# Normalised tokens kept turned in DRAM: attention loads them turned instead of transposing them on TensorE

## The chip, the cores and the metric

One NeuronCore of a Trainium2 chip runs the whole program. Its engines are TensorE (PE; its weight loads are shown as PEld), VectorE (DVE), ScalarE (ACT), GpSimd (POOL) and SyncE (SP), which issues transfers; sixteen DMA engines carry the transfers of all queues. The metric is the time of one execution in microseconds (us), the median of several runs.

## The reference

The input is x, 8 batches of 512 tokens with 128 features. xn is the layer norm of x. The output is x + attention(xn) + ffn(xn), where ffn adds a shared expert, three of 31 routed experts and xn itself.

```python
xn = _layernorm(x, axis=-1)
q, k, v = (hidden @ W).reshape(B, S, 16, 64)          # of xn, for Wq, Wk, Wv
scores = einsum('bqhd,bkhd->bhqk', q, k) / 8 + position_bias
ctx = einsum('bhqk,bkhd->bqhd', softmax(scores), v).reshape(B, S, 1024)
attention = ctx @ Wo
shared = gelu(xn @ ws1 + bs1) @ ws2 + bs2
routed = sum over the top 3 of softmax(xn @ Wr + br) of gate * expert_e(xn)
out = x + attention + (shared + routed + xn)
```

## The kernel before

**Stages.** A prologue normalises all 4096 tokens, computes router logits and the shared expert for each batch c of 0 to 7 and prepares batch 0's first query and key pair. Attention then runs for batches 0 and 1, with the routing arithmetic and the scatter of tokens to expert slots beside it; the routed experts follow; then attention for batches 2 to 7, with the gathering of expert outputs on POOL beside it.

**Attention.** A batch has 8 head pairs hp, and a pair 8 score tiles k (step m = 8 hp + k) of 128 queries by 512 keys. In a step PE computes a score tile in two products (L1143, L1144), DVE adds the position bias and takes the minimum (L662), ACT takes the exponential (L847), and three steps later PE transposes it (L1060) and ACT copies the transposed tile out of PSUM (L821). Between these stand the products of the next pairs' queries (`project_queries`, L987 to L989) and keys, the products with the values (`attend_half`, L1080) and the output product (`mix`, L1091). Each engine runs its own list in program order and waits on semaphores; the order is written out by hand in the `attend` function of each engine.

**Turned tokens in attention.** All projections need the batch's tokens turned, features on the partitions, split into a high and a low part (`xnT`). The next batch's are made in step m = 52 (`TOKENS_AT`: hp = 6, k = 4). SP has loaded the tokens into `xs` long before (`load_tokens`, L318 to L320). PE transposes the four 128 by 128 tiles into a PSUM bank (`turn_tokens`, L1037 to L1042). ACT, after the exponential of step 52, a copy of a turned tile and a cast of keys (L814), copies the bank to the high part (`high_tokens`, L804). DVE, after its L662 of step 53, subtracts for the low part (`low_tokens`, L494). Two steps on, at k = 6, PE's query product for the next batch's first pair waits for that (L1193). The step occurs seven times, for batches 1 to 7; batch 0's turned tokens come from the prologue (L916 and L735, which read SBUF).

**Prologue.** For each batch c PE transposes the tokens (L1006), ACT copies the bank to `xnT_pro[c % 2]` (L913), and PE multiplies that with the router weights (L1016) and the shared expert's first weights (L1018). ACT applies the Gelu (L923), PE multiplies again (L1035), ACT adds the bias (L931). DVE takes the top three logits (L739 to L752). ACT also splits the weights (L936) and casts the first queries and keys (L809, L814). Before its first exponential ACT waits until the normalised tokens and all eight shared outputs are stored (L937, L938), since attention's tiles lie in the same buffer; DVE waits for the stored tokens (L762).

**SP's queue in the prologue.** After the input and the first four bias strips SP waits for the normalisation, stores the normalised tokens in two halves (L311), loads strips 4 to 7, and then for each c waits for a shared output, stores it (L315) and loads one more strip (L305). After that it loads batch 1's tokens (L320) and sends sixteen zero fills of the expert slots (L339). POOL fetches tokens for the scatter (L403) once the tokens are stored.

```python
            for a in range(2):
                sp.dma_start(xn_dram[a * NT // 2:(a + 1) * NT // 2].rearrange("t p d -> p t d"), xn_half[a]).then_inc(xn_stored, 16)
            load_strips(4, 8)
            for c in range(B):
                sp.wait_ge(shared_done, c + 1)
                sp.dma_start(shared_dram[c], shared_pro[c]).then_inc(shared_stored, 16)
                load_strips(B + c, B + c + 1)
```

Of the kernel before, what the change touches and what calls it, by code (L numbers as in the profile page):

```python
# [9 lines left out]
F32 = mybir.dt.float32  # L10
# [7 lines left out]
P = 128  # L18
B, S, D = 8, 512, 128
H, DH = 16, 64  # L20
HP = H // 2
QT = S // P
NT = B * QT
# [21 lines left out]
FREE = 8  # L45
# [6 lines left out]
def attention_moe(nc, x, Wq, Wk, Wv, Wo, table, ws1, bs1, ws2, bs2, expert_rows, Be2, Wr, br, onehot, out):  # L52
    ctx = ExitStack()
    with ctx:
        def sb(name, shape, dt=F32):
            return ctx.enter_context(nc.sbuf_tensor(name, shape, dt))

        def sem(name):
            return ctx.enter_context(nc.semaphore(name))


        bias_dram = nc.dram_tensor("bias_by_position", [H, REL + 1], F32)
        xn_dram = nc.dram_tensor("normalised", [NT, P, D], F32)
        shared_dram = nc.dram_tensor("shared_outputs", [B, D, S], F32)
        gates_dram = nc.dram_tensor("gates_by_expert", [B, E, S], F32)
# [5 lines left out]
        HIGH, LOW = range(2)  # L71
# [10 lines left out]
        ident = sb("ident", [P, P])  # L82
# [12 lines left out]

        xs = sb("xs", [P, QT, D])
        xnT = sb("xnT", [D, 2, S], F32R)

# [29 lines left out]
        score_bank, turn_bank, proj_bank, ctx_bank, att_bank = bank[0:2], bank[2:4], bank[4:6], bank[6], bank[7]  # L128
# [22 lines left out]
        def by_expert(words):  # L151
# [56 lines left out]

        xs_loaded, xs_turned, xnT_high, xnT_ready, shared_loaded, gates_loaded = map(sem, (
            "xs_loaded", "xs_turned", "xnT_high", "xnT_ready", "shared_loaded", "gates_loaded"))  # L210
        v_projected, v_ready = map(sem, ("v_projected", "v_ready"))
# [13 lines left out]
        def cnt(n):  # L225

            return n + FREE

        def dma(n):

            return 16 * (n + FREE)
# [32 lines left out]
        def head_start(eng, sems, by=FREE):  # L264
            for s in sems:
                eng.sem_inc(s, by)
# [23 lines left out]
        def _(sp):  # L290
# [12 lines left out]
            def load_strips(first, end):  # L303
                for h in range(first, end):
                    sp.dma_start(strip[:, h, :], bass.AP(bias_dram, h * (REL + 1), [[1, P], [1, STRIP]])).then_inc(strips_loaded[h // 2], 16)  # L305

            load_strips(0, 4)
            sp.wait_ge(even_ready, B // 2)
            sp.wait_ge(odd_ready, B // 2)
            for a in range(2):  # L310
                sp.dma_start(xn_dram[a * NT // 2:(a + 1) * NT // 2].rearrange("t p d -> p t d"), xn_half[a]).then_inc(xn_stored, 16)  # L311
            load_strips(4, 8)
            for c in range(B):
                sp.wait_ge(shared_done, c + 1)
                sp.dma_start(shared_dram[c], shared_pro[c]).then_inc(shared_stored, 16)  # L315
                load_strips(B + c, B + c + 1)

            def load_tokens(i):  # L318
                sp.wait_ge(xs_turned, cnt(i))
                sp.dma_start(xs[:, :, :], xn_dram[bass.ds(i * QT, QT)].rearrange("t p d -> p t d")).then_inc(xs_loaded, 16)  # L320

# [11 lines left out]

            sp.wait_ge(xn_stored, 32)
            load_tokens(1)
            sp.wait_ge(zeros_ready, 1)
# [144 lines left out]
        def _(dve):  # L481
            w = nc.vector
# [9 lines left out]
            def low_tokens(i):  # L492
                dve.wait_ge(xnT_high, cnt(i + 1))
                w.tensor_tensor(xnT[:, LOW, :], proj_bank[0][:, :], xnT[:, HIGH, :].bitcast(F32), ALU.subtract).then_inc(xnT_ready, 1)  # L494

# [302 lines left out]
        def _(act):  # L798
# [3 lines left out]
            def high_tokens(i):  # L802
                act.wait_ge(xs_turned, cnt(i + 1))
                a_.copy(xnT[:, HIGH, :], proj_bank[0][:, :]).then_inc(xnT_high, 1)  # L804

# [100 lines left out]
            for c in range(B + 2):  # L906
                if c < B:
                    act.wait_ge(pro_turned, c + 1)
                    if c >= 2:
                        act.wait_ge(hidden_ready, c - 1)  # L910
                    if c == 2:
                        act.wait_ge(xnT_ready, cnt(1))
                    a_.copy(xnT_pro[c % 2], bank[2 + c % 2][:, :]).then_inc(pro_copied, 1)  # L913
                if c == 0:
# [59 lines left out]
        def _(pe):  # L974
            T = nc.tensor
            head_start(pe, [xs_turned], FREE + 1)
            head_start(pe, [v_projected, q_projected, k_projected, scored, turned, attended, mixed, att_turned, shares_turned,
# [22 lines left out]
            for c in range(B + 2):  # L1000
# [27 lines left out]
                if c >= 2:  # L1028
# [6 lines left out]
                    T.matmul(bank[6 + c % 2][:, :], ws2_sb[:, :], hidden_pro[c % 2], start=True, stop=True).then_inc(shared_projected, 1)  # L1035

            def turn_tokens(i):  # L1037
                pe.wait_ge(xs_loaded, dma(i + 1))
                pe.wait_ge(shares_ready, cnt(HP * i - 2))
                for t in range(QT):  # L1040
                    last = T.transpose(proj_bank[0][:, t * P:(t + 1) * P], xs[:, t, :], ident[:, :])
                last.then_inc(xs_turned, 1)  # L1042

# [86 lines left out]
            def attend(i, first, last, early=False):  # L1130
                next_values = not last and not (early and not first)
                for m in range(SCORES):
# [39 lines left out]
                    if k == 3 and pair_after:  # L1172
# [5 lines left out]
                        project_keys(p + 1, (hp + 1) % HP)  # L1178
                    if not last and m == TOKENS_AT:
                        turn_tokens(i + 1)  # L1180
                    for j in range(V_BEFORE, V_COUNT):
# [114 lines left out]
```

## Time and profile before

| what | value |
|---|---|
| median of 3 runs | 1178.3 us (1175.91, 1178.3, 1179.98) |
| the profiled execution | 1172.24 us |
| its span in the profile | 1170.8 us |
| mean granted TensorE clock | 0.988 of full speed |
| PE busy | 1102.7 us, 94% of the span |
| DVE busy | 872.1 us, 74% |
| ACT busy | 874.7 us, 75% |
| POOL busy | 307.0 us, 26% |

Times in the profile count from the start of the span; 1.4 us of the profiled execution lie around it. An engine's busy time is the time in which it executes; the chain of work that ended last is followed back from the last instruction, at each step to what released it. An idle time that a row shows in brackets stands before that row's instruction, with what ended it. A busy PE is not PE at its peak, because matmuls overlap and their ends are modelled. PEclk is the granted TensorE clock as a share of 2.4 GHz.

### The profile page before, as it was taken

To read this page: it belongs to the slowest core of one execution; us is meant where nothing else is said; L and a number is where in the kernel's file an instruction comes from. 1 tells how busy PE (TensorE), PEld (TensorE's weight loads), DVE (VectorE), ACT (ScalarE), POOL (GpSimd) and SP (SyncE) were. 2 spreads that over 40 slices of the span, in tenths; PEclk is the share of its full clock that TensorE was granted. 3 is DMA by queue.
4 is the path that set the end of the run, shared out by engine and by line. 5 is a ranking of instruction groups with operands and counts; after the bars stand their busy time and mean duration, and the time that the engine had idled before them with its cause. 6 is when DMAs were issued, how large, how long until landed. Compare 5 with 4: busy or idle time off the path is not lost.

```text
span 1170.8 us, 22953 instructions
## 1 busy us (share of the span) xinstructions
PE 1102.7 (94%) x6997; PEld 789.4 (67%) x6997; DVE 872.1 (74%) x2723; ACT 874.7 (75%) x2022; POOL 307.0 (26%) x343
## 2 busy tenths in 40 slices
PE   2979999999989989999999999999999999999997
PEld 1546667777668866667677677767776677677764
DVE  5869987787745558877777777777777787777773
ACT  3747887788846667677788878877788788887884
POOL 1300677750011157771340025000700060002000
PEclk9979999999999989999999999999999999999999
DMA  6890112110267721110110001000100020000000
GB/s 219 300 347 1 46 60 91 67 41 6 65 225 208 216 83 48 48 49 13 39 37 1 1 21 55 1 1 22 54 2 1 2 68 8 1 2 21 1 1 10
DMA packets 67546, 72.61 MB, mean 62 GB/s; under 512 B 6449, under 2 KB 55376, under 8 KB 67184
## 3 DMA queue, kind: packets, MB, share of 16 engines
q1 hardware_dynamic: 36496, 35.56, 9.4%
q0 software_dynamic: 8224, 19.41, 5.5%
q10 hardware_dynamic: 22720, 16.32, 4.3%
q8 instruction: 55, 0.90, 0.3%
q14 instruction: 51, 0.42, 0.1%
HBM read 41.34 MB, written 29.93 MB: 61 GB/s over the span
## 4 chain that ended last, share of the span: by engine, by line
PE 80%; DVE 8%; issue 5%; DMA 2%; ACT 2%; DVEq 2%; SPq 1%; ACTq 0%
PE bank L1080 20%; PE bank L1060 19%; PE bank L1144 9%; PE bank L1143 9%; PE bank L1091 5%; PE bank L987 4%; PE bank L989 3%; PE bank L988 3%; PE bank L1067 2%; DVE ctxT L528 2%; PE bank L1230 2%; DVEq L775 1%; PE bank L1237 1%; DMA arena<-_attn_hidden_states_dram 1%; DMA arena<-in_expert_rows_dram 1%
## 5 line engine op out<-in xcount | busy, mean ns | idle before, releaser
L847 ACT ACTIVATE arena<-arena,zmin 128x512 f32<-128x512 f32 x512 | 371.5, 726 | 150.2 <-DVE zmin L662 145.4
L662 DVE CUSTOM_DVE_ANT_0 arena<-bank,strip 128x512 f32<-128x512 f32 x512 | 350.7, 688 | 108.2 <-issue 97.7
L821 ACT COPY arena<-bank 128x512 f32<-128x512 f32 x512 | 295.0, 577 | 60.7 <-PE bank L1060 56.8
L1060 PE MATMUL bank<-mirror,arena 128*128 128x128 f32 x2048 | 315.7, 277 | 12.9 <-ACT arena L821 12.8
L1060 PEld LDWEIGHTS bank<-mirror,arena 128*128 128x128 f32 x2048 | 241.8, 141 | 122.2 <-ACT arena L847 42.4
L1143 PE MATMUL bank<-keys,q_high 128*128 128x512 f32 x512 | 250.0, 488 | 9.9 <-DVE zmin L662 4.9
L1080 PE MATMUL bank<-arena 128*64 128x256 f32 x2048 | 249.8, 386 | 0.6 <-DVE arena L550 0.6
L1080 PEld LDWEIGHTS bank<-arena 128*64 128x64 f32 x2048 | 136.4, 137 | 104.0 <-issue 41.9
L1144 PE MATMUL bank<-keys,q_low 128*128 128x512 f32 x512 | 204.8, 400 | 0.0
L1143 PEld LDWEIGHTS bank<-keys,q_high 128*128 128x128 f32 x512 | 97.8, 191 | 37.3 <-issue 25.0
L456 POOL TENSOR_TENSOR xin_rest<-xr,xin_rest 128x512 f32<-128x512 f32 x8 | 10.3, 1286 | 425.0 <-DVE o L544 425.0
L1144 PEld LDWEIGHTS bank<-keys,q_low 128*128 128x128 f32 x512 | 98.5, 192 | 22.6 <-issue 14.4
L452 POOL DMA_INDIRECT picked<-expert_outputs,slot_b x96 | 93.2, 971 | 34.2 <-issue 29.2
L847 ACT ACTIVATION_READ_ACCUMULATOR arena<-arena,zmin 128x1 f32 x512 | 98.0, 191 | 0.0
L512 DVE TENSOR_TENSOR keys<-bank,keys 64x512 fp32r<-64x512 f32 x128 | 88.1, 688 | 10.2 <-ACT keys L814 6.5
L500 DVE SCALAR_TENSOR_TENSOR q_low<-bank,q_own 64x512 fp32r<-64x512 f32 x128 | 87.8, 686 | 3.6 <-ACT q_own L809 2.7
L661 DVE MEMSET zmin<- 128x1 f32 x512 | 30.2, 59 | 65.8 <-PE bank L1144 60.8
L814 ACT CAST keys<-bank 64x512 fp32r<-64x512 f32 x128 | 74.7, 583 | 1.9 <-PE bank L989 0.3
L1091 PE MATMUL bank<-ctxT,wo 128*128 128x512 f32 x128 | 69.5, 625 | 2.7 <-DVE ctxT L528 1.2
L415 POOL DMA_INDIRECT expert_slots<-xr,slot_of x48 | 48.5, 1011 | 78.0 <-DVE slot_of L595 63.7
L507 DVE CAST q_high<-q_own 64x512 fp32r<-64x512 f32 x128 | 61.9, 483 | 2.1
L508 DVE CAST q_high<-q_own 64x512 fp32r<-64x512 f32 x128 | 57.6, 450 | 1.7
(176 smaller groups left out, 1337.2 us busy)
## 6 DMA issues: line engine op xcount, KB each, us to landing
expert_slots<-picked SPq DMA_DIRECT2D x16, 512.0 KB, 11.1
picked<-expert_slots SPq DMA_DIRECT2D x32, 256.0 KB, 3.0
expert_outputs<-arena ACTq DMA_DIRECT2D x32, 256.0 KB, 3.2
strip<-bias_by_position SPq DMA_DIRECT2D x16, 448.0 KB, 5.9
xr<-normalised POOLq DMA_DIRECT2D x12, 256.0 KB, 3.3
arena<-in_expert_rows_dram ACTq DMA_DIRECT2D x1, 2698.5 KB, 9.6
arena<-_attn_hidden_states_dram SPq DMA_DIRECT2D x8, 256.0 KB, 8.8
normalised<-arena SPq DMA_DIRECT2D x2, 1024.0 KB, 6.1
```

The costliest lines, as they stand in the source:

```text
L452: g.indirect_dma_start(out=picked[:, t, k, :], out_offset=None, in_=expert_dram[:, :], in_offset=bass.IndirectOffsetOnAxis(ap=slot_b[:, t, ...
L500: last = w.scalar_tensor_tensor(reversed_rows(q_low[own, parity, a, :]), tiles(proj_bank[0][own, :]), -SCALE, reversed_rows(q_own[own, :]. ...
L512: w.tensor_tensor(keys[half_of(1 - a), parity, a, :], proj_bank[1][half_of(a), :], keys[half_of(a), parity, a, :].bitcast(F32), ALU.subtra ...
L662: w.tensor_tensor_reduce(out=probs[:, m % RING, :], in0=score_bank[m % 2][:, :], in1=strip[:, u, (QT - 1 - qt) * P:(QT - 1 - qt) * P + S], ...
L814: a_.copy(keys[half_of(a), parity, a, :], proj_bank[1][half_of(a), :]).then_inc(k_high_ready, 1)
L821: a_.copy(pT[:, half % 2, a, :, m % 2 * P:(m % 2 + 1) * P], turn_bank[m % 2][:, :].rearrange("p (k q) -> p k q", k=QT)).then_inc(pT_ready, 1)
L847: a_.activation(tile, tile, ACT.Exp, bias=zmin[:, k:k + 1], scale=-1.0, accum_out=psums[:, parity, qt, a:a + 1]).then_inc(exped, 1)
L1060: last = T.transpose(turn_bank[m % 2][:, kt * P:(kt + 1) * P], probs[:, m % RING, kt * P:(kt + 1) * P], mirror[:, :])
L1080: last = T.matmul(ctx_bank[half_of(a), rows], v[h * 2 // H][:, kt, h % (H // 2) * DH:(h % (H // 2) + 1) * DH], pT[:, part, a, kt, :], star ...
L1091: T.matmul(att_bank[:, :], wo[:, hp, :], ctxT[:, hp % 2, :], start=hp == 0, stop=hp == HP - 1).then_inc(mixed, 1)
L1143: T.matmul(score_bank[m % 2][:, :], q_high[:, parity, a, rows], keys[:, parity, a, :], start=True, stop=False)
L1144: T.matmul(score_bank[m % 2][:, :], q_low[:, parity, a, rows], keys[:, parity, a, :], start=False, stop=True).then_inc(scored, 1)
```

## The change

The prologue also stores each `xnT_pro` buffer, as SP's first transfer for that batch, in a new tensor in DRAM (`normalised_turned`). The other stores and strip loads of the prologue are put into the same loop: the first half of the tokens and strips 4 to 7 after batch 3's turned store, the second half after batch 7's, a shared output and a strip from c = 2 on. From c = 2 on ACT's copy into `xnT_pro` waits until the store of two batches before has landed. In attention `load_tokens` reads the turned tensor into `xs`, released by `low_tokens` of the batch before instead of by the transposes. The function `turn_tokens` and its call are gone, and `high_tokens` and `low_tokens` read `xs` (`staged`) instead of the PSUM bank; `high_tokens` waits for the load and for the last key product of the batch before.

```diff
@@ -61,6 +61,7 @@
         xn_dram = nc.dram_tensor("normalised", [NT, P, D], F32)
+        xnT_dram = nc.dram_tensor("normalised_turned", [B, D, S], F32)
         shared_dram = nc.dram_tensor("shared_outputs", [B, D, S], F32)
@@ -94,6 +95,7 @@
         xs = sb("xs", [P, QT, D])
+        staged = xs[:, :, :].rearrange("p t d -> p (t d)")
         xnT = sb("xnT", [D, 2, S], F32R)
@@ -206,8 +208,9 @@
 
-        xs_loaded, xs_turned, xnT_high, xnT_ready, shared_loaded, gates_loaded = map(sem, (
-            "xs_loaded", "xs_turned", "xnT_high", "xnT_ready", "shared_loaded", "gates_loaded"))
+        turned_stored = [sem(f"turned_stored{c}") for c in range(2)]
+        xs_loaded, xnT_high, xnT_ready, shared_loaded, gates_loaded = map(sem, (
+            "xs_loaded", "xnT_high", "xnT_ready", "shared_loaded", "gates_loaded"))
         v_projected, v_ready = map(sem, ("v_projected", "v_ready"))
@@ -305,19 +308,23 @@
             load_strips(0, 4)
-            sp.wait_ge(even_ready, B // 2)
-            sp.wait_ge(odd_ready, B // 2)
-            for a in range(2):
-                sp.dma_start(xn_dram[a * NT // 2:(a + 1) * NT // 2].rearrange("t p d -> p t d"), xn_half[a]).then_inc(xn_stored, 16)
-            load_strips(4, 8)
-            for c in range(B):
-                sp.wait_ge(shared_done, c + 1)
-                sp.dma_start(shared_dram[c], shared_pro[c]).then_inc(shared_stored, 16)
-                load_strips(B + c, B + c + 1)
+            for c in range(B + 2):
+                if c < B:
+                    sp.wait_ge(pro_copied, c + 1)
+                    sp.dma_start(xnT_dram[c], xnT_pro[c % 2]).then_inc(turned_stored[c % 2], 16)
+                if c % 4 == 3:
+                    a = c // 4
+                    sp.dma_start(xn_dram[a * NT // 2:(a + 1) * NT // 2].rearrange("t p d -> p t d"), xn_half[a]).then_inc(xn_stored, 16)
+                if c == 3:
+                    load_strips(4, 8)
+                if c >= 2:
+                    sp.wait_ge(shared_done, c - 1)
+                    sp.dma_start(shared_dram[c - 2], shared_pro[c - 2]).then_inc(shared_stored, 16)
+                    load_strips(B + c - 2, B + c - 1)
 
             def load_tokens(i):
-                sp.wait_ge(xs_turned, cnt(i))
-                sp.dma_start(xs[:, :, :], xn_dram[bass.ds(i * QT, QT)].rearrange("t p d -> p t d")).then_inc(xs_loaded, 16)
+                sp.wait_ge(xnT_ready, cnt(i))
+                sp.dma_start(xs[:, :, :].rearrange("p t d -> p (t d)"), xnT_dram[bass.ds(i, 1)].rearrange("a d s -> d (a s)")).then_inc(xs_loaded, 16)
 
@@ -332,6 +339,8 @@
             sp.wait_ge(xn_stored, 32)
+            for c in range(2):
+                sp.wait_ge(turned_stored[c], 16 * B // 2)
             load_tokens(1)
@@ -491,7 +500,7 @@
                 dve.wait_ge(xnT_high, cnt(i + 1))
-                w.tensor_tensor(xnT[:, LOW, :], proj_bank[0][:, :], xnT[:, HIGH, :].bitcast(F32), ALU.subtract).then_inc(xnT_ready, 1)
+                w.tensor_tensor(xnT[:, LOW, :], staged, xnT[:, HIGH, :].bitcast(F32), ALU.subtract).then_inc(xnT_ready, 1)
 
@@ -800,8 +809,9 @@
             def high_tokens(i):
-                act.wait_ge(xs_turned, cnt(i + 1))
-                a_.copy(xnT[:, HIGH, :], proj_bank[0][:, :]).then_inc(xnT_high, 1)
+                act.wait_ge(xs_loaded, dma(i + 1))
+                act.wait_ge(k_projected, cnt(HP * i))
+                a_.copy(xnT[:, HIGH, :], staged).then_inc(xnT_high, 1)
 
@@ -910,6 +920,8 @@
                         act.wait_ge(xnT_ready, cnt(1))
+                    if c >= 2:
+                        act.wait_ge(turned_stored[c % 2], 16 * (c // 2))
                     a_.copy(xnT_pro[c % 2], bank[2 + c % 2][:, :]).then_inc(pro_copied, 1)
@@ -973,7 +985,6 @@
             T = nc.tensor
-            head_start(pe, [xs_turned], FREE + 1)
             head_start(pe, [v_projected, q_projected, k_projected, scored, turned, attended, mixed, att_turned, shares_turned,
@@ -1033,13 +1044,6 @@
                     T.matmul(bank[6 + c % 2][:, :], ws2_sb[:, :], hidden_pro[c % 2], start=True, stop=True).then_inc(shared_projected, 1)
-
-            def turn_tokens(i):
-                pe.wait_ge(xs_loaded, dma(i + 1))
-                pe.wait_ge(shares_ready, cnt(HP * i - 2))
-                for t in range(QT):
-                    last = T.transpose(proj_bank[0][:, t * P:(t + 1) * P], xs[:, t, :], ident[:, :])
-                last.then_inc(xs_turned, 1)
 
@@ -1176,8 +1180,6 @@
                         project_keys(p + 1, (hp + 1) % HP)
-                    if not last and m == TOKENS_AT:
-                        turn_tokens(i + 1)
                     for j in range(V_BEFORE, V_COUNT):
```

## Rows read from the trace of the kernel before

**Rows 1.** The page: the chain that ended last, shares of the span by engine.

```profile
PE 80%; DVE 8%; issue 5%; DMA 2%; ACT 2%; DVEq 2%; SPq 1%; ACTq 0%
```

**Rows 2.** The chain in order of time, batch 6, step 52: start, us, what.

```profile
1014.24 0.44 PE bank L1041 x4
```

**Rows 3.** Timeline around batch 6, step 52: start, us, engine, line, operation; idle before.

```profile
1014.07 0.60 PE L1041 MATMUL bank<-ident,xs 128*128 128x128 f32 x4
...
1016.99 0.59 ACT L804 CAST xnT<-bank 128x512 fp32r<-128x512 f32 x1
...
1017.61 0.69 DVE L494 TENSOR_TENSOR xnT<-bank,xnT 128x512 fp32r<-128x512 f32 x1 [1.73 <-ACT xnT L804]
...
1018.35 0.50 PE L987 MATMUL bank<-xnT,wq 128*128 128x512 f32 x1
...
1020.62 0.47 PE L1143 MATMUL bank<-keys,q_high 128*128 128x512 f32 x1 [0.41 <-DVE zmin L662]
```

**Rows 4.** Busy time of each engine, 1012 to 1018: PE, PEld, DVE, ACT, POOL.

```profile
1012.00:1018.00 6.00, 6.00 (x43) 4.37 (x42) 3.84 (x14) 5.95 (x14) 0.00 (x0) 1.00 0.00 1
```

**Rows 5.** Timeline of ACT, prologue and first exponential.

```profile
36.59 0.69 ACT L931 ACTIVATE arena<-bank,bs_sb 128x512 f32<-128x512 f32 x1 [0.84 <-PE bank L1035]
...
38.11 0.59 ACT L913 COPY ctxT<-bank 128x512 f32<-128x512 f32 x1
...
41.16 0.59 ACT L913 COPY ctxT<-bank 128x512 f32<-128x512 f32 x1
...
46.33 0.58 ACT L913 COPY ctxT<-bank 128x512 f32<-128x512 f32 x1
...
49.37 0.58 ACT L913 COPY ctxT<-bank 128x512 f32<-128x512 f32 x1
...
61.99 1.28 ACT L847 ACT_TABLE_LOAD   x1 [3.90 <-DVE zmin L662]
```

**Rows 6.** Timeline of SP's issues, prologue.

```profile
31.24 1.80 SPq L311 DMA_DIRECT2D normalised<-arena  x2
...
58.11 0.34 SPq L315 DMA_DIRECT2D shared_outputs<-arena  x1
```

**Rows 7.** Shared output stores (L315), issue to landing: all eight, then the last alone.

```profile
DMA to landing us min/median/max: 2.4/4.4/7.6
...
DMA to landing us min/median/max: 3.7/3.7/3.7
```

**Rows 8.** All engines by stretch; last: granted clock, DMA share, GB/s.

```profile
27.00:32.00 5.00, 5.00 (x18) 3.86 (x18) 3.57 (x21) 4.98 (x11) 0.41 (x1) 1.00 0.00 0
32.00:38.00 6.00, 6.00 (x23) 3.88 (x23) 2.51 (x18) 3.71 (x6) 1.26 (x4) 1.00 1.10 333
...
44.00:52.00 8.00, 8.00 (x40) 5.03 (x40) 7.69 (x40) 5.35 (x10) 4.34 (x6) 1.00 1.03 403
...
64.00:72.00 8.00, 5.23 (x12) 2.78 (x12) 4.70 (x11) 2.21 (x7) 0.00 (x0) 0.50 1.04 410
```

**Rows 9.** The prologue's own split of tokens, by line: ns min/median/max.

```profile
L916 ACT CAST xnT<-ctxT x1: 618/618/618, 27.0 to 27.0; 128x512 fp32r<-128x512 f32 x1
...
L735 DVE TENSOR_TENSOR xnT<-ctxT,xnT x1: 691/691/691, 27.7 to 27.7; 128x512 fp32r<-128x512 f32 x1
```

**Rows 10.** DMA issues: queue, operation, count, KB each, median us to landing.

```profile
strip<-bias_by_position SPq DMA_DIRECT2D x16, 448.0 KB, 5.9
...
normalised<-arena SPq DMA_DIRECT2D x2, 1024.0 KB, 6.1
shared_outputs<-arena SPq DMA_DIRECT2D x8, 256.0 KB, 4.4
```

**Rows 11.** Timeline of PE, end of the prologue.

```profile
51.64 0.97 PE L1016 MATMUL bank<-wr_sb,ctxT 128*128 128x31 f32 x8
...
55.63 1.02 PE L1035 MATMUL bank<-arena,shared 128*128 128x512 f32 x2
59.79 0.47 PE L1143 MATMUL bank<-keys,q_high 128*128 128x512 f32 x1 [3.13 <-DVE keys L512]
```

## The prediction

> **What bounds the kernel now.** I read the chain of work that ended last first [rows 1]: 80% of the span is TensorE (PE), most of it attention. So a PE instruction that goes is worth its time only if nothing else ends at the same moment. The four token transposes of a batch are on that chain, 0.44 us [rows 2]. Then I read the instructions around one of these seven steps, batch 6's [rows 3]. The four transposes (L1041) start at 1014.07. ScalarE's (ACT's) copy of their bank (L804) starts only at 1016.99, because ACT is in the middle of exponentials, copies and key casts: 5.95 us busy out of 6 [rows 4]. VectorE's (DVE's) L494 waits for that copy, 1.73 us here, starts at 1017.61, takes 0.69 and ends at 1018.30. PE's next query product (L987), which needs it, starts at 1018.35. The reader is to see a tie: PE arrives there just when ACT and DVE deliver. After it PE waits 0.41 for DVE's next reduction of scores (L662), which stood behind L494.
>
> Last I read the prologue, since the change stores there. ACT's copies out of PSUM (L913), one for each batch c, come about 3 us apart: c = 3 at 38.11, c = 6 at 46.33, c = 7 at 49.37; its first exponential's table load is at 61.99 [rows 5]. SyncE's (SP's) queue sends both halves of the normalised tokens at 31.24 and the last shared output at 58.11 [rows 6]; the latter needs 3.7 us to land, against 2.4 at best [rows 7]. So it lands at 61.8, and ACT, which waits for all eight (L938), starts 0.2 later. The 16 DMA engines do nothing from 27 to 32 and are full from 32 to 52, at 333 and then 403 GB/s [rows 8].
>
> **The change, part by part.**
>
> *Transposes out of attention.* 7 x 0.44 = 3.1 us of PE work go [rows 2]. ACT's start of the copy doesn't move: it waits for its own earlier work, not for PE. L494 then ends when it did, and PE, arriving 0.44 earlier, waits 0.44 for it. I take 0; the bounds are 0 and -3.1.
>
> *ACT's copy from SBUF, DVE's difference from SBUF.* The nearest rows are the prologue's own pair [rows 9]: the ACT cast from SBUF takes 618 ns, against 586 for L804 (0.59 in [rows 3]), so +0.03 x 7 = +0.2 us, straight on the path L804 to L494 to L987. DVE's takes 691 ns, as now: 0. The two waits ahead of the copy (tokens loaded, last key product done) are long met: the last key product stands one score ahead of this step on PE, and the tokens were loaded a batch earlier. Without that cover they would cost ACT what the load is late.
>
> *Loads by batch.* Seven as before, 256 KB each, in 2 KB rows, released by L494 instead of by the transposes, some 4 us later (1014.5 to 1018.3), and read a whole batch later: 0. For batch 1, SP now waits first for all stores of tokens and of turned tokens, and the sixteen zero fills of the expert slots come behind that wait. Their reader, the scatter on POOL, needs routing, three pairs into batch 0: 0; without that cover it would be the delay below once more.
>
> *The prologue's queue.* SP issues eight more stores of 256 KB (0.34 us of SP's time each, as the shared store [rows 6]) and everything behind them in a new order: the first half of the tokens and strips 4 to 7 after copy 3, the second half after copy 7; each turned store waits for its copy, with the strips and shared outputs behind it. From copy 6 on, the copy waits until the store of two batches earlier has landed; behind this wait on ACT stand the Gelus, shared outputs and query and key casts, for which PE and DVE wait.
>
> Stores 0 to 2 fall into the idle stretch before or thin traffic: 0. Copies 2 to 5 have 5 us or more from store to rewrite, against 2.4 to land on a quiet queue: 0. But copy 3 ends at 38.7, so the first half goes out 7.5 us later than now, and the time in which the queue was full is lost. The sizes [rows 10] are 0.262 MB for a store, 1.049 for a half and 0.459 for a strip. Shared output 0 (ready at 37.3 [rows 5]) and strip 8, 0.72 MB, begin 0.8 us after their issue, as the halves did (31.24 to 32), and at 403 GB/s have passed by 40.0. Behind them come, up to the last shared output, five turned stores 1.31, two halves 2.10, ten strips 4.59 and seven shared 1.84: 9.83 MB. Halves at 333 GB/s take 6.3 us, the other 7.73 MB at 403 take 19.2: passed at 65.5. Landing lags by 2.4 less the store's own 0.65, about 1.8: 67.3. POOL's two fetches of tokens (0.52 MB, 1.3 us) start once the second half has landed and share the engines: 68.6. Against 61.8 that is **+6.8 us** on ACT's first exponential, and everything in pair 0 hangs on that.
>
> The other path through the prologue: copy 6 needs store 4. Before it pass the first half (3.15 us) and 3.08 MB (7.6 us): 50.8, landed 52.6, so copy 6 is 6.3 us late. Store 5 is 0.98 MB behind: 55.0, copy 7 is 5.7 late. PE's logits of batch 7 came 1.7 after copy 7's end (51.64 [rows 11]), so this path is late by 4.0, and DVE's first reduction comes at about 66, hidden under 68.6. If the queue were faster, these 4.0 would be late next.
>
> The rate is the choice that matters. By 410 GB/s throughout, the best stretch [rows 8], and no lag the delay is +2.1; that is the low end. I take 333 and 403 because those are the rates with these very tensors in the queue. The Trainium skill, "DMA: Bandwidth & Descriptors", section "Where 436 GB/s comes from", has HBM traffic bound at some 358 GB/s for a core; by that the 9.83 MB would take 27.5 us and the delay would be 2 us more. The rows at 403 and 410 stand above it, so I keep the rows.
>
> **Sum.** 0 + 0.2 + 6.8 = +7.0 us. The profiled execution took 1172.2 (span 1170.8 and 1.4 around it): 1179.2. It lies 6.1 below the median of the runs, 1178.3, so I carry the 7.0 to the median: 1185.3 us.
>
> **The rivals.**
>
> *A, not slower: the stores hide.* If the queue drains faster than it ever did here, or other queues yield to it, store 4 lands before copy 6 and the last shared output within 4 us. The point is a landing of at most 4.6 us from copy 4's end at 41.75. For it: five idle microseconds from 27 [rows 8]. Against it: copy 3 comes after that stretch, and shared outputs sent into this queue landed after 4.4 us at the median and 7.6 at most [rows 7]. If PE's 3.1 us also count in full, 1175.2.
>
> *B, much slower: the clock.* PE stands still while copy 6 waits. In this trace PE idled 3.13 us before 59.79 [rows 11], and its granted clock is then 0.50 (1.2 GHz) from 64 to 72 [rows 8]. Late copies mean a gap of about 4 us at 49. The PE work from the logits of batch 7 on, 51.64 to 56.6 [rows 11], takes 5.0; at half clock 10: 4.0 + 5.0 = +9.0, and up to +12.7 if the step before (3 us) is also halved in speed and outlasts copy 7's wait. I take +10.5: 1188.8. For it: the size of the gap. Against: the clock may have returned before the last product. The Trainium skill, "TensorE: Matmul & The Clock Gate", section "HAM oscillation — how this bites in real kernels", describes just this: matmul groups parted by DMA waits start cold again.
>
> *C, half hidden.* Pair 0 is slow already, at half clock [rows 8]. If its slow stretch ends where it ended before, part of the late start costs nothing: some +2.5, 1180.8. Against it: ACT's exponential 0 feeds the query cast, DVE and the values, one after another.
>
> **How the numbers follow.** Forecast 0.50, A 0.10, B 0.22, C 0.18. The range runs from 1178.3 + 2.1 - 3.1, about 1177, to B's upper end, 1191. Within 0.3% (3.5 us, about what a measurement of this kernel can tell from no change) lie half of A and two thirds of C: 0.17. Faster is the rest of A: 0.05. Slower are the forecast, B and a third of C: 0.78.
>
> **What would show it.** In the profile after: copies 6 and 7 at about 52.6 and 55, ACT idle before them and released by a DMA; the last shared output landing near 68; ACT's first exponential 6 to 7 us late, and the DMA engines thinly used until 38. In attention, L804 still directly behind ACT's key cast, DVE's wait of 1.7 unchanged, and a gap of about 0.4 before the query product where the transposes were. If batches are shorter by 0.4 each, the tie is misread; if copies 6 and 7 keep their times, the queue is; if the gap before the first score brings a longer half-clock stretch, it is B.

## The result, and the profile after

The changed kernel takes 1185.08 us, the median of seven runs (1179.1 to 1188.47); the kernel before takes 1176.09 in seven runs (1175.82 to 1179.98). The ratio is 1.0084, 95% interval 1.0055 to 1.0114: **slower by 9.0 us between the medians**. The profiled execution of the changed kernel took 1179.1 (span 1177.5). That is the lowest of its runs and only 6.9 above the profiled one of before; why it is so low is told at the end of this section.

In reading order, first ACT's timeline in the prologue (start, length, line, and in brackets the idle time before with what ended it); L925 is the copy of the turned tokens, for c = 3, 4, 5, 6 and 7 here, L857 the exponential.

```profile
38.07 0.59 ACT L925 COPY ctxT<-bank 128x512 f32<-128x512 f32 x1
41.12 0.59 ACT L925 COPY ctxT<-bank 128x512 f32<-128x512 f32 x1
44.17 0.59 ACT L925 COPY ctxT<-bank 128x512 f32<-128x512 f32 x1
...
54.06 0.58 ACT L925 COPY ctxT<-bank 128x512 f32<-128x512 f32 x1 [7.68 <-DMA normalised_turned<-ctxT]
...
56.46 0.58 ACT L925 COPY ctxT<-bank 128x512 f32<-128x512 f32 x1 [0.64 <-DMA normalised_turned<-ctxT]
...
70.42 1.28 ACT L857 ACT_TABLE_LOAD   x1 [3.97 <-DVE zmin L671]
```

Copies up to c = 5 stand where they stood [rows 5]. Copy 6 starts at 54.06 instead of 46.33, copy 7 at 56.46 instead of 49.37, and both are released by a landed store of a turned buffer. The first exponential's table load is 8.4 us late (70.42 against 61.99), and VectorE ends the wait, not a DMA. Next the timeline of SP's issues.

```profile
26.98 7.03 SPq L314 DMA_DIRECT2D normalised_turned<-ctxT  x3
...
39.06 0.43 SPq L317 DMA_DIRECT2D normalised<-arena  x1
39.54 4.89 SPq L308 DMA_DIRECT2D strip<-bias_by_position  x4
...
46.13 1.39 SPq L314 DMA_DIRECT2D normalised_turned<-ctxT  x1
...
57.44 0.43 SPq L317 DMA_DIRECT2D normalised<-arena  x1
...
66.48 0.33 SPq L322 DMA_DIRECT2D shared_outputs<-arena  x1
```

Copy 4 ends at 41.71, but its store is issued only at 46.13: ahead of it SP issues four strips, which takes 4.89 us behind the first half, then a shared output and a strip. The store lands 7.8 us after its issue. The last shared output goes out at 66.48 instead of 58.11 [rows 6] and lands after 3.2 us, at 69.7, just before VectorE's reduction is done at 70.3. Now PE's timeline over the same stretch; L1027 are logits, L1029 and L1046 the shared expert, L1147 the first score.

```profile
48.55 0.60 PE L1017 MATMUL bank<-ident,arena 128*128 128x128 f32 x4
54.70 1.91 PE L1027 MATMUL bank<-wr_sb,ctxT 128*128 128x31 f32 x8 [5.56 <-ACT ctxT L925]
56.43 2.06 PE L1029 MATMUL bank<-ctxT,shared 128*128 128x512 f32 x2
58.28 1.90 PE L1046 MATMUL bank<-arena,shared 128*128 128x512 f32 x2
59.98 1.00 PE L1027 MATMUL bank<-wr_sb,ctxT 128*128 128x31 f32 x8
...
68.03 0.47 PE L1147 MATMUL bank<-keys,q_high 128*128 128x512 f32 x1 [3.00 <-DVE keys L521]
```

PE idles 5.56 us, and the work behind the gap takes twice as long: 1.91 for eight logit products, against 0.97 before [rows 11] and 1.00 for the next eight here. The windows show why (busy time of PE, PEld, DVE, ACT and POOL, then granted clock, DMA share and GB/s).

```profile
27.00:32.00 5.00, 4.99 (x18) 3.85 (x18) 3.60 (x21) 4.98 (x11) 0.39 (x1) 1.00 0.27 106
32.00:38.00 6.00, 6.00 (x23) 3.91 (x23) 2.55 (x18) 3.78 (x6) 1.28 (x4) 1.00 0.12 45
...
40.00:52.00 12.00, 9.15 (x48) 5.89 (x47) 10.59 (x56) 5.88 (x9) 5.77 (x8) 1.00 1.05 336
44.00:52.00 8.00, 5.15 (x24) 2.92 (x22) 7.28 (x37) 2.13 (x4) 4.35 (x6) 1.00 1.04 341
52.00:57.00 5.00, 2.30 (x9) 2.21 (x10) 0.31 (x2) 2.29 (x4) 0.33 (x1) 0.62 1.05 413
57.00:60.00 3.00, 3.00 (x5) 1.03 (x4) 2.04 (x16) 0.73 (x2) 0.70 (x2) 0.50 1.03 306
```

From 32 to 38 the transfers run at 45 GB/s where they ran at 333 [rows 8]; the DMA engines are full from 40 on, but until 52 they move 336 GB/s, where the kernel before reached 403 from 44 to 52 [rows 8]; 413 comes after. The granted clock is 0.50 (1.2 GHz) while PE works off copy 6. The Trainium skill, "TensorE: Matmul & The Clock Gate", section "HAM oscillation — how this bites in real kernels", describes product groups that start cold behind a wait for a DMA; these rows agree.

The chain that ended last still is PE's for the most part, 75% after 80% [rows 1]:

```profile
PE 75%; DVE 8%; issue 6%; ACT 4%; DVEq 3%; DMA 2%; SPq 1%; ACTq 0%
```

In attention the timeline around batch 6's step 52 shows the tie [rows 3] as it was, with the transposes gone.

```profile
1023.08 0.58 ACT L824 CAST keys<-bank 64x512 fp32r<-64x512 f32 x1
1023.68 0.62 ACT L814 CAST xnT<-xs 128x512 fp32r<-128x512 f32 x1
...
1024.34 0.69 DVE L503 TENSOR_TENSOR xnT<-xs,xnT 128x512 fp32r<-128x512 f32 x1 [2.08 <-ACT xnT L814]
...
1025.09 0.50 PE L998 MATMUL bank<-xnT,wq 128*128 128x512 f32 x1 [0.31 <-DVE xnT L503]
...
1027.35 0.47 PE L1147 MATMUL bank<-keys,q_high 128*128 128x512 f32 x1 [0.41 <-DVE zmin L671]
```

L814 still stands directly behind the key cast, VectorE waits 2.08 for it instead of 1.73 [rows 3], and PE now stands still before the query product. The pair with this step takes 15.52 us (first score to first score) in batches 3 to 6, against 15.48 before.

**Why the profile shows less than the medians.** Up to the third pair of batch 0 the profiled run has lost 11.9 us (first score 8.2, the first two pairs 3.7), and in batch 2 it gets 5.8 back: 119.8 us against 125.7. In that batch POOL gathers expert outputs. Two rows each of VectorE and POOL in batch 2, before:

```profile
470.58 2.09 DVE L507 CAST q_high<-q_own 64x512 fp32r<-64x512 f32 x1
...
473.87 2.13 DVE L507 CAST q_high<-q_own 64x512 fp32r<-64x512 f32 x1
```

```profile
471.07 1.31 POOL L456 TENSOR_TENSOR xin_rest<-xr,xin_rest 128x512 f32<-128x512 f32 x1
472.76 2.96 POOL L458 TENSOR_TENSOR picked<-picked,gate_b 128x1536 f32<-128x1536 f32 x1 [0.38 <-DMA picked<-expert_outputs,slot_b]
```

A cast that takes 0.42 us by itself takes 2.1 beside POOL's arithmetic. Batch 2 has eight casts longer than 0.9 us before, and only three in the changed kernel's profiled run, where the two mostly missed each other; what they take over 0.42 us adds up to 10.6 us and to 4.8. The difference, 5.9, is about that of the batch. Batch 2 took 119.8 there and 125.8 in a second profile of the same kernel (below), so this is not a gain of the change.

### The profile page after: what moved, and what is told of

Read it like the earlier page. It is cut to its first block, busy times and chain, and to the rows that moved or that the text cites. A ratio compares the mean times of both kernels' runs of the same rounds, so it can differ in the third digit from the quotient of the medians.

```text
span 1177.5 us, 22905 instructions
## 1 busy us (share of the span) xinstructions
PE 1105.9 (94%) x6969; PEld 790.9 (67%) x6969; DVE 868.8 (74%) x2723; ACT 874.7 (74%) x2022; POOL 307.1 (26%) x343
## 4 chain that ended last, share of the span: by engine, by line
PE 75%; DVE 8%; issue 6%; ACT 4%; DVEq 3%; DMA 2%; SPq 1%; ACTq 0%
PE bank L1084 19%; PE bank L1064 17%; PE bank L1148 8%; PE bank L1147 8%; PE bank L1095 6%; PE bank L998 4%; PE bank L1000 3%; PE bank L999 3%; DVEq L784 3%; PE bank L1071 2%; DVE ctxT L537 2%; ACT arena L857 1%; ACT arena L831 1%; DVE arena L792 1%; DVE arena L786 1%
## 5 line engine op out<-in xcount | busy, mean ns | idle before, releaser
L857 ACT ACTIVATE arena<-arena,zmin 128x512 f32<-128x512 f32 x512 | 371.4, 725 | 146.8 <-DVE zmin L671 142.1
L1147 PE MATMUL bank<-keys,q_high 128*128 128x512 f32 x512 | 250.5, 489 | 7.9 <-DVE zmin L671 3.0
L1147 PEld LDWEIGHTS bank<-keys,q_high 128*128 128x128 f32 x512 | 98.1, 192 | 34.8 <-issue 24.9
L857 ACT ACTIVATION_READ_ACCUMULATOR arena<-arena,zmin 128x1 f32 x512 | 97.9, 191 | 0.0
L670 DVE MEMSET zmin<- 128x1 f32 x512 | 30.2, 59 | 67.3 <-PE bank L1148 61.2
L1095 PE MATMUL bank<-ctxT,wo 128*128 128x512 f32 x128 | 69.7, 626 | 2.8 <-DVE ctxT L537 1.2
L517 DVE CAST q_high<-q_own 64x512 fp32r<-64x512 f32 x128 | 57.4, 448 | 1.7
L516 DVE CAST q_high<-q_own 64x512 fp32r<-64x512 f32 x128 | 56.9, 444 | 2.1
```

The lines of the kernel that those rows point to most:

```text
L857: a_.activation(tile, tile, ACT.Exp, bias=zmin[:, k:k + 1], scale=-1.0, accum_out=psums[:, parity, qt, a:a + 1]).then_inc(exped, 1)
L1095: T.matmul(att_bank[:, :], wo[:, hp, :], ctxT[:, hp % 2, :], start=hp == 0, stop=hp == HP - 1).then_inc(mixed, 1)
L1147: T.matmul(score_bank[m % 2][:, :], q_high[:, parity, a, rows], keys[:, parity, a, :], start=True, stop=False)
```

## The experiments

Nine kernels were compared in rounds with the kernel before (1175.6 to 1176.2 us in these), and one, the changed kernel again, was profiled once. "Copy 7 to first score" is ACT's copy of c = 7 to PE's first score, start to start: 10.42 us before, 11.57 after.

A whole prologue can lie earlier or later from one profile to the next. With the prologue of before, the copy for c = 5 ("copy 5") starts at 44.21 in the kernel before, at 45.50 in the attention alone and at 42.52 in the transposes sooner, and the first score always comes 15.57 to 15.58 us behind it. So a lateness is read from copy 5 of the same profile (us from its start to the start of the others):

| profile | copy 6 | copy 7 | first score | first exponential's table load |
|---|---|---|---|---|
| before | 2.12 | 5.16 | 15.58 | 17.78 |
| the change | 9.89 | 12.29 | 23.86 | 26.25 |
| the change again | 9.80 | 12.21 | 26.11 | 30.43 |
| four buffers | 2.11 | 5.16 | 15.45 | 24.42 |
| strips last | 2.11 | 5.16 | 15.57 | 17.78 |
| prologue alone | 9.83 | 12.21 | 23.97 | 26.17 |
| kept busy | 10.03 | 12.36 | 21.41 | 25.77 |
| halves early | 7.45 | 9.80 | 20.63 | 24.47 |

**Four buffers.** The turned buffers become four, so that a copy waits for the store of four batches before.

```diff
-        xnT_pro = [ctxT[:, c, :] for c in range(2)]
+        xnT_pro = [ctxT[:, 0, :], ctxT[:, 1, :], part_of_arena(2, 1), part_of_arena(3, 1)]
...
-                    if c >= 2:
-                        act.wait_ge(turned_stored[c % 2], 16 * (c // 2))
+                    if c >= 4:
+                        act.wait_ge(turned_stored[c % 4], 16)
```

> Four buffers for the prologue's turned tokens instead of two, so that a copy waits for the store of four batches earlier, which has long landed. Theory (queue, two paths): copies 6 and 7 are back at 46.3 and 49.4, PE has no gap at 49, but the same bytes stand ahead of the last shared output, which lands at about 67 where it lands at 61.8 before: ACT's first exponential comes 4 to 6 us later than before, total +4 to +6 us (1.004 to 1.005). Rival (the copies' wait is all of it): +0 to +1 us. Rival (clock): as the wait theory, since PE no longer stands still.

Ratio 1.0042 [1.0023, 1.0061], 1180.84 us. Its ACT timeline, copies 6 and 7 (L927) and the table load:

```profile
47.36 0.58 ACT L927 COPY arena<-bank 128x512 f32<-128x512 f32 x1
...
50.41 0.58 ACT L927 COPY arena<-bank 128x512 f32<-128x512 f32 x1
...
69.67 1.28 ACT L859 ACT_TABLE_LOAD   x1 [10.54 <-DMA shared_outputs<-arena]
```

The copies are on time and the first score comes at 60.70, but the exponential waits for the last shared output until 69.67, which is 6.6 us late against its own copy 5. There are two ways to be late, about equally long: the buffer's reuse, and the bytes ahead of the last shared output. Taking the first away leaves the second.

**Strips last.** Strips 4 to 15 are loaded behind the last shared output; all else as changed.

```diff
-                if c == 3:
-                    load_strips(4, 8)
...
                     sp.dma_start(shared_dram[c - 2], shared_pro[c - 2]).then_inc(shared_stored, 16)
-                    load_strips(B + c - 2, B + c - 1)
+            load_strips(4, H)
```

> As the changed kernel, two buffers, but strips 4 to 15 are loaded after the last shared output instead of between the stores. Theory (queue): store 4 has only the first half of the tokens before it, lands by 45, copies 6 and 7 keep the times of before (46.3, 49.4), the first score comes at 59.8 to 60.5, total +0 to +1 us against before. Rival (a store that a copy must wait for costs by itself, whatever is queued): copies 6 and 7 late by 2 us or more each and the total +4 us or more. Neither sees a wait for strips in pair 2, some 45 us on.

Ratio 0.9994 [0.9975, 1.0013], 1176.87 us. The same rows of ACT:

```profile
46.91 0.58 ACT L923 COPY ctxT<-bank 128x512 f32<-128x512 f32 x1
...
49.96 0.58 ACT L923 COPY ctxT<-bank 128x512 f32<-128x512 f32 x1
...
62.58 1.28 ACT L855 ACT_TABLE_LOAD   x1 [3.91 <-DVE zmin L669]
```

The stores, the waits and the two buffers are all there, and the whole loss is gone: twelve strips, 5.5 MB, stood ahead of stores for which engines wait.

**Attention alone.** The prologue of before, and the change's attention; batches 1 to 7 load stored shared outputs, equal in size, in place of turned tokens, so its output is not the reference's.

```diff
-                sp.wait_ge(xs_turned, cnt(i))
-                sp.dma_start(xs[:, :, :], xn_dram[bass.ds(i * QT, QT)].rearrange("t p d -> p t d")).then_inc(xs_loaded, 16)
+                sp.wait_ge(xnT_ready, cnt(i))
+                sp.dma_start(staged, shared_dram[bass.ds(i, 1)].rearrange("a d s -> d (a s)")).then_inc(xs_loaded, 16)
```

> The kernel before with the change's attention alone: no transposes, high and low parts from SBUF; the prologue stays, no turned store is made, and batches 1 to 7 load the stored shared outputs in place of the turned tokens, so their attention is computed on other numbers. Theory (tie): the pair with the step takes 15.52 us against 15.48 in batches 3 to 6, PE waits 0.4 for DVE's low part, total +0.3 us, no difference that can be told. Rival (PE is the bound there): the pair takes 15.04, total -3.1 us.

Ratio 0.9981 [0.9956, 1.0005], 1175.16 us: no difference that can be told from none, and the pair with the step takes 15.51 to 15.52. 3.1 us of PE work were taken away and nothing came of it. The interval alone would also hold the rival's -3.1 us; the pair, 15.5 and not 15.04, decides.

**Prologue alone.** The change's prologue with the attention of before; the turned tokens are stored and never read.

```diff
+                    if c >= 2:
+                        act.wait_ge(turned_stored[c % 2], 16 * (c // 2))
                     a_.copy(xnT_pro[c % 2], bank[2 + c % 2][:, :]).then_inc(pro_copied, 1)
```

> The kernel before with the change's prologue alone: turned stores, waits and the new order of SP's queue, but attention loads and transposes as before. Theory: all of the loss is here: copies 6 and 7 at about 54 and 56.5, first score at about 68, total +8 to +10 us (1.007 to 1.0085). Rival (attention carries part of the loss, by the wait of PE or by a new wait on the loads): +4 us or less.

Ratio 1.0103 [1.0078, 1.0127], 1187.06 us in four runs from 1175.36 to 1190.66, 10.9 us over the kernel before and a little more than the expected 8 to 10; copies 6 and 7 at 53.88 and 56.26, first score at 68.02, pair with the step 15.48. With the run before, this puts all of the loss into the prologue.

**Kept busy.** The change, and five products into a bank that nobody reads, on PE while copy 6 is waited for.

```diff
+                    if c == 7:
+                        pe.wait_ge(logits_read, c - 2)
+                        for _ in range(5):
+                            T.matmul(bank[0][:, :], ident[:, :], part_of_arena(8, 1), start=True, stop=True)
                     pe.wait_ge(pro_copied, c)
```

> The changed kernel with five products of 512 columns on PE, into a bank that is free then and not read, while PE waits for copy 6; outputs unchanged. Theory (clock adds to the wait): the copies stay at 54.1 and 56.5, but the granted clock stays at 1.00 from 48 to 64, the products behind copy 6 take their 3 us and not 6, and the first score comes 2 to 3 us earlier than in the changed kernel, at about 65.5; total 2 to 3 us less than the changed kernel, 1.006 to before. Rival (the wait for the stores is all): first score at 68 as in the changed kernel, ratio 1.008 to 1.010.

Ratio 1.0106 [1.0065, 1.0146], 1186.43 us. PE's first logits behind copy 6, and ACT's copy 7 and table load:

```profile
56.32 1.08 PE L1031 MATMUL bank<-wr_sb,ctxT 128*128 128x31 f32 x8 [1.40 <-ACT ctxT L925]
```

```profile
58.01 0.59 ACT L925 COPY ctxT<-bank 128x512 f32<-128x512 f32 x1 [0.58 <-DMA normalised_turned<-ctxT]
71.42 1.28 ACT L857 ACT_TABLE_LOAD   x1 [5.94 <-DMA shared_outputs<-arena]
```

The logits take 1.08 instead of 1.91: the clock did not fall. Copy 7 to first score shrinks to 9.05 us from 11.57, so the half clock cost 2.5 there; against copy 5 the first score comes 2.5 us sooner than in the change. But the table load comes only 0.5 sooner, and the total did not improve, which the theory had wanted: now the last shared output lands last.

**Halves early.** The change with both halves stored as soon as the tokens are normalised, and the strips still between.

```diff
-                if c % 4 == 3:
-                    a = c // 4
-                    sp.dma_start(xn_dram[a * NT // 2:(a + 1) * NT // 2].rearrange("t p d -> p t d"), xn_half[a]).then_inc(xn_stored, 16)
+                if c == 1:
+                    sp.wait_ge(even_ready, B // 2)
+                    sp.wait_ge(odd_ready, B // 2)
+                    for a in range(2):
+                        sp.dma_start(xn_dram[a * NT // 2:(a + 1) * NT // 2].rearrange("t p d -> p t d"), xn_half[a]).then_inc(xn_stored, 16)
```

> The changed kernel with both halves of the normalised tokens stored where they were before, after the normalisation, behind turned store 1; strips stay between the stores. Theory (queue, lost time): the queue is full again from 32, store 4 has four strips and no half before it and lands at 48 to 50, copies 6 and 7 are 2 to 4 us late, the last shared output lands 5 to 6 us earlier than in the changed kernel, total +2 to +4 us against before. Rival (the bytes added decide, not where the halves stand): total +6 us or more, copies as late as in the changed kernel (54, 56.5).

Ratio 1.0082 [1.0054, 1.0110], 1184.47 us. This was a miss: I had thought the halves' later place to be most of the loss. Copies 6 and 7 come at 52.49 and 54.84, against copy 5 2.4 to 2.5 us sooner than in the change, and the table load at 69.51, 1.8 sooner and again released by the last shared output. So the place of the halves counts for a part of the copies' lateness (5.3 us are left of 7.8), but no gain in the total can be told; with the run of the strips it is the strips ahead of the awaited stores that matter.

**First pair kept busy.** Strips last, and four products that nobody reads ahead of the first score, to see if the slow first pair is the clock's doing.

```diff
+            for _ in range(4):
+                T.matmul(bank[2][:, :], ident[:, :], part_of_arena(8, 1), start=True, stop=True)
             pe.wait_ge(logits_read, B)
             pe.wait_ge(shared_done, B)
```

> Strips last, and four products of 512 columns on PE into a free bank that is not read, in the gap of 3.1 us before the first score; outputs unchanged. Theory (the slow first pair is the clock's): the granted clock does not fall at 60, pair 0 takes 3 to 6 us less than its 23.7, total -3 to -6 us against before. Rival (the first pair's own chain of ACT, DVE and value products): pair 0 within 1 us of 23.7, total within 1.5 us of before.

Ratio 1.0023 [1.0000, 1.0045], 1176.78 us: the clock falls at 67.3 instead of 61, and the first pair takes 24.59 us, not less than the 23.66 without the products. The total and the pair are as the rival had them, but the test is weak: the products moved the low clock and did not remove it, as it now lasts from 67.3 to 77.5, inside the pair. That the pair is held by its own chain is likely and not shown.

**Sooner copy.** Strips last, and `high_tokens` on ACT one step sooner, ahead of the key casts of step 51. The turned load is there by then, and needs no PSUM bank.

```diff
+                    if not last and m == TOKENS_AT - 1:
+                        high_tokens(i + 1)
                     if k in (3, 4) and (hp < HP - 1 or not last):
                         high_keys(p + 1, 1 - parity, k - 3)
...
-                    if not last and m == TOKENS_AT:
-                        high_tokens(i + 1)
```

> Strips last (as the earlier run), and ACT makes the high part one step sooner, in step 51 ahead of the key casts instead of behind them in step 52: possible because it waits for no transposes. Theory (the tie at the query product, ACT's order as the late side): DVE's wait for the high part (2.1 us a step) shrinks below 0.3, PE's wait before the query product goes, and the pair with the step takes 14.3 to 14.6 us instead of 15.52; 7 x 1.0 = 7 us, total -6 to -8 us against before (0.993 to 0.995). Rival (PE or the score chain holds that pair anyway): pair at 15.1 or more, total -3 us at most.

Ratio 0.9918 [0.9894, 0.9942], 1164.79 us: faster than both kernels. Its timeline around batch 6's step:

```profile
1008.53 0.64 ACT L812 CAST xnT<-xs 128x512 fp32r<-128x512 f32 x1
...
1009.41 0.69 DVE L501 TENSOR_TENSOR xnT<-xs,xnT 128x512 fp32r<-128x512 f32 x1
...
1011.77 0.48 PE L996 MATMUL bank<-xnT,wq 128*128 128x512 f32 x1
```

No row has a bracket: VectorE does not wait for ACT nor PE for VectorE, and the pair takes 14.33 to 14.34 us instead of 15.52.

**Transposes sooner.** The control: the kernel before, with the transposes and their copy one step sooner.

```diff
-                    if not last and m == TOKENS_AT:
+                    if not last and m == TOKENS_AT - 1:
                         turn_tokens(i + 1)
```

(and the two edits of the sooner copy on ACT)

> The kernel before, with the four token transposes one step sooner on TensorE (behind the key product of step 51) and ScalarE's copy of them one step sooner as well (ahead of the key casts of step 51). It asks whether the gain of the run with the sooner copy needs the change at all. Theory: what counts is the copy's place on ScalarE's list, not whether the tokens come turned; the transposes still cost TensorE 0.44 us in each of seven batches. Pair with the step 14.6 to 14.9 us instead of 15.48 (loaded turned and copied sooner: 14.33), total 5 to 7.5 us under the kernel before, 1168 to 1171. Rival: the transposes end too late for the sooner copy, ScalarE waits for TensorE with its key casts behind it, and the pair stays at 15.3 to 15.7: 1174 to 1178. A gain of 9 or more would say that the transposes cost nothing even then.

Ratio 0.9940 [0.9915, 0.9966], 1170.27 us. The total is as the theory had it; the pair takes 15.22 to 15.23, more than its 14.6 to 14.9, and part of the gain is in the next pair (15.75 against 16.22). A batch takes 121.8 us in this profile, against 122.5 before and 121.0 with the sooner copy of loaded tokens. Of the 0.8 between the last two the transposes are 0.44; PE also waits 0.33 each time for ACT to clear their bank (2.3 us in seven steps). So about half of the gain comes with the new order alone (0.74 of 1.50 us a batch, 5.7 of 10.8 us of the medians), and in these runs the rest came only with the change.

**The change again.**

> The changed kernel itself, profiled a second time. Its first profile shows batch 2 at 119.8 us, 5.9 less than the kernel before, where the other runs of this study show either about 119 or 124 to 128, whatever was edited. Theory: that is the luck of where POOL's arithmetic meets VectorE's query casts, and not a gain of the change; another profile shows the casts beside POOL at about 2 us again and batch 2 at 124 to 128, and the time nearer 1185 than 1179. Rival: the change itself moved the two apart; then batch 2 is again under 121. A second profile at 119 is possible by luck too and would leave it open. The prologue repeats: copies 6 and 7 at 54.1 and 56.5, first score at 68.0, each within 0.4.

1188.6 us. Batch 2 takes 125.8. ACT's rows:

```profile
52.13 0.58 ACT L925 COPY ctxT<-bank 128x512 f32<-128x512 f32 x1 [7.59 <-DMA normalised_turned<-ctxT]
...
54.54 0.59 ACT L925 COPY ctxT<-bank 128x512 f32<-128x512 f32 x1 [0.66 <-DMA normalised_turned<-ctxT]
...
72.76 1.28 ACT L857 ACT_TABLE_LOAD   x1 [5.89 <-DMA shared_outputs<-arena]
```

The copies come 1.9 us sooner than in the first profile, outside the 0.4 expected, but so does copy 5 (42.33 against 44.17): against it they are as late as there. The clock is low from 49 to 63 and copy 7 to first score takes 13.90 us, so the first score, at 68.44, comes 2.3 us later behind copy 5 than in the first profile. This time the last shared output, issued at 66.89, needs 5.8 us to land and decides.

## Why the prediction was right, and where it was not

The forecast was 1185.3, and the median came to 1185.08. Two errors of some 2 us cancel in that: the base, 1178.3, was the median of three runs, and seven gave 1176.09; and the delay was put at 7.0, where the medians differ by 9.0. That the number came so near is luck: in both profiles the path that was to be hidden was longer than the one that was to decide.

- **The tie in attention: right.** L503 ends no sooner, PE waits instead of transposing, nothing is gained. The attention alone, and the sooner copy which undoes the tie, show it from both sides. The SBUF source costs 0.03 us a batch (619 ns against 586), as worked out.
- **The queue in the prologue: right in its mechanism, short in one size.** The first half goes out at 39.06, traffic is thin until 38, copies 6 and 7 wait for the landed stores, and the loss is gone when the strips go behind. But against copy 5 they are 7.8 and 7.1 us late (7.7 and 7.1 in the second profile), where 6.3 and 5.7 were forecast; that the second profile has them at 52.13 and 54.54, near the forecast 52.6 and 55.0, comes of its earlier prologue. The forecast gave the first half and 3.08 MB 10.8 us, at 333 and 403 GB/s; at the 336 GB/s of 40 to 52 they take 12.3.
- **The step that failed** is "this path is late by 4.0, and DVE's first reduction comes at about 66, hidden under 68.6". The path through the copies is late by 8.2 (first score 68.03 against 59.79), not 4.0. It took off 1.7 us for PE's slack at copy 7 and had PE at full speed. Copy 7 is late by 7.1 and not 5.7. The kept-busy run has the slack, 1.4 us (10.42 less 9.05). But with the gap unfilled the clock halves and costs 2.5 us in one profile and 4.9 in the other (11.57 and 13.90 less 9.05): 7.1 - 1.4 + 2.5 = 8.2, and 10.5 in the second profile. The mechanism of rival B, given a chance of 0.22 as a case of its own, is thus a part of what happened in both profiles.
- **What ends last** was read wrongly with it. The prediction had the last shared output leave a full queue at 65.5 whatever PE did. In fact it is made by the late PE path and issued as soon as it is ready, at 66.48 and 66.89; then either its landing (3.2 or 5.8 us) or VectorE's first reduction ends the wait. The four buffers show the queue by itself: 6.6 us late against copy 5, where 6.8 was forecast.
- **"Everything in pair 0 hangs on that": right.** Pairs 0 and 1 of batch 0 did not absorb any of the delay. They took 45.9 us, and 48.2 in the second profile, against 42.3 before; but with the prologue of before they also took 45.0 in the attention alone and in the transposes sooner, so most of the 3.7 is not shown to be the change's. The low clock lasts longer too, 70 to 87 against 60 to 74, as it does in those two (62 to 79 and 59 to 76); that the one causes the other was not shown, and the run that moved the low stretch did not shorten the first pair.
- **Rivals A and C** are out: store 4 landed 12.3 us after copy 4's end, where A needed at most 4.6, and in the two profiles of the change no part of the late start was given back.
- **The rate.** 413 GB/s are reached again from 52 to 57, but only behind 336 from 40 to 52; why the rate was lower there was not settled. The Trainium skill, "HBM Reference", section "Specifications (TRN2)", puts a core that streams alone at about 425 GB/s, and the rows at 413 agree with that. For the whole queue it was right to keep the rows over the bound of 358, which would have made the delay 8.8 and not 6.8: the four buffers show 6.6.

## What to carry to other kernels

A wait that frees a buffer for reuse is only as short as the whole queue ahead of that store: list everything issued before it, and put transfers that nobody needs soon (here the bias strips) behind those that somebody waits for. When two profiles are compared, read lateness from an instruction ahead of the change's first effect, as a whole stretch can lie earlier or later. When work is taken off the busiest engine at a place where three engines meet at the same moment, look whether the other two can be moved as well; here the transposes' time came back only with one instruction a step sooner on ScalarE. When a delay is priced, price the path also at the lower clock that the engine may have after the gap; here that was 2.5 to 4.9 us.

## What the runs showed of the hardware

**Casts beside POOL.** VectorE's cast ended 0.28 to 0.29 us after POOL's operation in each of four places, two before (472.67 and 476.00, POOL's ends 472.38 and 475.72) and two in the second profile of the change; the other long casts of these two profiles, and the three of the first profile of the change, end 0.28 to 0.29 behind a POOL operation as well. The Trainium skill, "SBUF — State Buffer", section "SBUF: two separate sides", says that the two engines share a pair of ports under an exclusive lock, and that the loser blocks fully. The ends agree with that. By the Trainium skill the one that starts first has the pair; in two of the four places the cast starts 0.3 to 0.5 us ahead of POOL's row and still waits. POOL's spans are rough, so this stays open. It is worth some 6 us of the whole run (125.7 less 119.8), and what makes the two meet was not settled: the same changed kernel had both.

**Issuing.** Behind a 1 MB half, SP needs 4.89 us to issue four strips (4.91 behind both halves in the kernel before) and 1.39 us for one turned store, which takes 0.33 in a free queue.
